# A graph layer and a Mamba block on one core: chunks written out, ScalarE's side work cut in smaller pieces

**Profile.** The page is one execution under the profiler, slowest core; times in us unless marked ns, Lnnn a source line. Parts: engine busy times, 40 slices in busy tenths (PEclk is TensorE's granted clock), DMA queues, the critical chain, the costliest instruction groups (busy, mean ns, idle before and its releaser), DMA issues.

```text
span 2417.5 us, 39735 instructions
## 1 busy us (share of the span) xinstructions
PE 1942.8 (80%) x9224; PEld 1296.0 (54%) x9224; DVE 2213.0 (92%) x2548; ACT 1300.4 (54%) x2300; POOL 1676.1 (69%) x1395
## 2 busy tenths in 40 slices
PE   6998968897889879896989698977988676766666
PEld 5776625554556446554555365645655443434444
DVE  5687449999999999999999999999999999999996
ACT  0111257556665656564755666565656575656432
POOL 1111158878787878787877788787878797788763
PEclk9999979998999989997999799988999798877567
DMA  8999425762486146723575257615772144111110
GB/s 315 392 416 414 165 62 162 193 173 71 127 219 191 49 140 178 209 89 102 160 203 149 63 146 204 188 46 148 196 206 60 38 111 118 54 35 44 35 35 9
DMA packets 229805, 357.52 MB, mean 148 GB/s; under 512 B 27024, under 2 KB 147472, under 8 KB 224944
## 3 DMA queue, kind: packets, MB, share of 16 engines
q1 hardware_dynamic: 215584, 335.62, 46.1%
q10 hardware_dynamic: 13968, 19.16, 2.3%
HBM read 331.33 MB, written 23.34 MB: 147 GB/s over the span
## 4 chain that ended last, share of the span: by engine, by line
POOL 36%; issue 34%; DVE 6%; PE 2%; POOLq 1%; ACT 1%; DVEq 0%; ACTq 0%
POOL big L506 29%; DVE yT L1269 3%; POOL big L496 3%; POOL big L489 3%; DVE big L1259 2%; PE bank_t L1019 1%; POOLq L505 1%; PE bank_d L1036 1%; POOL xo L483 1%; POOL big L491 0%; PE bank_a L989 0%; ACT decay L707 0%; DVE big L1278 0%; POOL rstd L476 0%; PE bank_a L953 0%
## 5 line engine op out<-in xcount | busy, mean ns | idle before, releaser
L506 POOL TENSOR_TENSOR big<-big,bcast 128x512 f32<-128x512 f32 x1024 | 1299.5, 1278 | 416.6 <-DVE big L1259 413.2
L1259 DVE TENSOR_TENSOR_SCAN big<-decay,state,big 128x512 f32<-128x512 f32 x1024 | 1303.2, 1273 | 69.9 <-ACT decay L707 30.4
L707 ACT ACTIVATE decay<-big,amat 128x512 f32<-128x512 f32 x1024 | 704.0, 690 | 805.8 <-DVE big L1259 794.1
L1019 PE MATMUL bank_t<-ident,big 128*128 128x128 f32 x4096 | 744.6, 311 | 410.5 <-DVE yT L1269 378.0
L1019 PEld LDWEIGHTS bank_t<-ident,big 128*128 128x128 f32 x4096 | 513.0, 156 | 879.1 <-DVE yT L1269 689.1
L1269 DVE SCALAR_TENSOR_TENSOR yT<-bank_t,ccol,yT 128x512 f32<-128x512 f32 x1024 | 741.5, 724 | 4.9 <-PE bank_t L1019 4.5
L926 PE MATMUL bank_g<-big,adj_r 128*128 128x256 f32 x1536 | 390.1, 388 | 0.0
L926 PEld LDWEIGHTS bank_g<-big,adj_r 128*128 128x128 f32 x1536 | 280.5, 195 | 53.5 <-issue 26.8
L953 PE MATMUL bank_a<-xlnT,win_c 128*128 (+1 forms) x512 | 294.4, 664 | 3.1 <-ACT big L640 2.1
L496 POOL TENSOR_TENSOR big<-big,th 128x512 f32<-128x512 f32 x128 | 163.3, 1276 | 33.6 <-ACT th L642 25.5
L468 POOL TENSOR_TENSOR ud<-ud,mhalf 128x1 f32<-128x1 f32 x32 | 17.6, 551 | 223.1 <-DVE ud L1196 223.1
(11 more groups left out here) (111 smaller groups left out, 1607.2 us busy)
## 6 DMA issues: line engine op xcount, KB each, us to landing
big<-in_adj SPq DMA_DIRECT2D x32, 2048.0 KB, 8.9
bcast<-b_scratch SPq DMA_DIRECT2D x256, 256.0 KB, 3.6
taps<-pre_scratch SPq DMA_DIRECT2D x224, 256.0 KB, 5.0
adj_r<-in_adjT SPq DMA_DIRECT2D x384, 128.0 KB, 3.0
big<-xw_scratch SPq DMA_DIRECT2D x384, 128.0 KB, 3.6
pre_scratch<-upre ACTq DMA_DIRECT2D x56, 256.0 KB, 6.0
adj_r<-in_adjT SPq DMA_DIRECT2D x32, 256.0 KB, 8.3
taps<-in_adjT SPq DMA_DIRECT2D x32, 256.0 KB, 8.9
```

What stands on the lines that cost most here:

```text
L506: nc.gpsimd.tensor_tensor(drive[:, unit % DRV_SLOTS, :], du[:, g * G + q, :], bcast[:, s % B_SLOTS, :], ALU.mult).then_inc(drive_ready, 1)
L707: nc.scalar.activation(decay[unit % DEC_SLOTS][:], delta[:, g * G + q, :], ACT.Exp, scale=amat[:, g * G + q, s:s + 1]).then_inc(decay_read ...
L1019: mm = nc.tensor.transpose(bank_t[b % T_BANKS][:, q * P:(q + 1) * P], hbuf[:, s % 2, q, b * P:(b + 1) * P], ident[:])
L1259: nc.vector.tensor_tensor_scan(hbuf[:, s % 2, q, :], decay[unit % DEC_SLOTS][:], drive[:, unit % DRV_SLOTS, :], state[:, s, g * G + q:g * ...
```

**Starting point.**

- median of 3 runs: 2420.31 us (2419.22 to 2421.89)
- profiled execution, its own time: 2419.3 us
- its span in the trace: 2417.5 us
- busy: VectorE (DVE): 2213.0 us, 92%
- busy: TensorE (PE): 1942.8 us, 80%
- busy: GpSimd (POOL): 1676.1 us, 69%
- busy: ScalarE (ACT): 1300.4 us, 54%

**Reference program.**

```python
a = adj + eye(N);  d = sum(a, 1) ** -0.5
x = x + relu((d[:, None] * a * d[None, :] @ layernorm(x)) @ W.T + b)
h = layernorm(x) @ W_fc1.T + b_fc1
u, z = split(h @ W_in.T)                        # 1024 channels each
u = silu(causal_conv_4_taps(u) + conv_b)
dt, B, C = split(u @ W_xproj.T)                 # 32, 16 and 16 columns
delta = softplus(dt @ W_dt.T + b_dt)
# per channel and per one of 16 states, along the rows:
h_t = exp(delta_t * A) * h_(t-1) + delta_t * u_t * B_t
y_t = sum over states of h_t * C_t
y = (y + u * D) * silu(z)
out = x + (y @ W_out.T) @ W_fc2.T + b_fc2
```

**Change tried.** The hardware loops over chunks 1 to 5 become Python loops, so that each chunk is written out. ScalarE's side work is split: a silu's tanh and half go in one unit and the `+ 1` in the next (`one_more`), a softplus's Abs and Relu in one unit and its Exp and Ln in the next (`softplus_log`). The tanh buffer `th` has two slots. The four low softplus tiles stand at units 102 to 111 in place of 100 to 106, and the table set of the logarithm stays loaded from there until the high softplus tiles of the next chunk are done. The second half of z moves from units 94 to 114 to units 86 to 98. The small projection (`dbc`) is summed up in the D bank, which the output products use, in place of an A bank. The graph layer's products and the rows' statistics stand at other units.

```diff
-Z_HIGH_AT = [94, 108, 112, 114]
-SKIP_AT = [[78, 86, 110, 117], [14, 21, 32, 42]]
-DBC_AT = [87, 88, 89, 90, 91, 91, 92, 93]
-C_AT = 98
-DT_LOW_AT = [100, 102, 104, 106]
+Z_HIGH_AT = [86, 94, 96, 98]
+SKIP_AT = [[78, 85, 110, 117], [14, 21, 32, 42]]
+DBC_AT = [90, 90, 91, 91, 92, 92, 93, 94]
+C_AT = 101
+DT_LOW_AT = [102, 105, 108, 111]
...
-X1_AT = [60, 61, 62, 115, 116, 117]
+X1_AT = [60, 61, 62, 122, 123, 124]
...
-ADJ_AT = [0] * ADJ_SLOTS + [x + 6 for x in GNN_AT[:NV - ADJ_SLOTS]]
+ADJ_AT = [4, 4, 4, 6, 6, 8, 8, 8] + [x + 6 for x in GNN_AT[:NV - ADJ_SLOTS]]
...
-        th = sb("th", T)
+        th = sb("th", 2, T)
...
-            with sp.Fori(1, NCH - 2) as k:
+            for k in range(1, NCH - 2):
                 chunk(k)
...
-            def halves(dst, bias, use, first=False):
+            held = {}
+
+            def halves(dst, bias, use):
                 src = take()
-                if not first:
-                    act.wait_ge(silu_done, use - 1)
-                nc.scalar.activation(th[:], src[:], ACT.Tanh, bias=bias, scale=0.5).then_inc(act_self, 1)
-                v = me.next()
+                if use > 2:
+                    act.wait_ge(silu_done, use - 2)
+                held["use"] = use
+                nc.scalar.activation(th[:, use % 2, :], src[:], ACT.Tanh, bias=bias, scale=0.5).then_inc(act_self, 1)
+                held["tanh"] = me.next()
                 nc.scalar.activation(dst, src[:], ACT.Identity, bias=bias, scale=0.5).then_inc(a_free, 1)
-                act.wait_ge(act_self, v)
-                nc.scalar.activation(th[:], th[:], ACT.Copy, bias=1.0).then_inc(tanh_ready, 1)
+            def one_more():
+                act.wait_ge(act_self, held["tanh"])
+                nc.scalar.activation(th[:, held["use"] % 2, :], th[:, held["use"] % 2, :], ACT.Copy, bias=1.0).then_inc(tanh_ready, 1)
...
                 nc.scalar.activation(delta[:, i, :], src[:], ACT.Relu, bias=bdt[:, i:i + 1]).then_inc(a_free, 1)
-                act.wait_ge(act_self, v)
+
+            def softplus_log(i):
+                act.wait_ge(act_self, held["abs"])
                 nc.scalar.activation(du[:, i, :], du[:, i, :], ACT.Exp, scale=-1.0).then_inc(act_self, 1)
                 act.wait_ge(act_self, me.next())
                 nc.scalar.activation(du[:, i, :], du[:, i, :], ACT.Ln, bias=1.0).then_inc(soft_ready, 1)
...
                     if y == DT_HIGH_AT[0]:
-                        log_tables()
                         act.wait_ge(drive_ready, k * UNITS + DRIVE_FREE)
                     softplus_terms(G + DT_HIGH_AT.index(y))
-                    if y == DT_HIGH_AT[-1]:
-                        tanh_tables()
+                if y - 1 in DT_HIGH_AT:
+                    softplus_log(G + DT_HIGH_AT.index(y - 1))
+                if y - 2 == DT_HIGH_AT[-1]:
+                    tanh_tables()
+                if y - 2 in Z_LOW_AT + Z_HIGH_AT or y - 1 in CONV_AT and not last:
+                    one_more()
...
+                if y + 1 == DT_LOW_AT[0]:
+                    log_tables()
                 if y in DT_LOW_AT:
                     if y == DT_LOW_AT[0]:
-                        log_tables()
                         act.wait_ge(drive_ready, k * UNITS + NS * G + DRIVE_FREE)
                     softplus_terms(DT_LOW_AT.index(y))
-                    if y == DT_LOW_AT[-1]:
-                        tanh_tables()
+                if y - 1 in DT_LOW_AT:
+                    softplus_log(DT_LOW_AT.index(y - 1))
...
             def dbc_product(k, i):
                 if i == 0:
-                    open_bank["dbc"] = fill_a()
+                    open_bank["dbc"] = fill_d()
...
                 if i == CT - 1:
-                    mm.then_inc(a_full, 1)
+                    mm.then_inc(d_full, 1)
```

More of the change, by code:

```diff
@@ L83 @@
 Z_LOW_AT = [22, 30, 40, 50]
-Z_HIGH_AT = [94, 108, 112, 114]
-SKIP_AT = [[78, 86, 110, 117], [14, 21, 32, 42]]
-DBC_AT = [87, 88, 89, 90, 91, 91, 92, 93]
-C_AT = 98
-DT_LOW_AT = [100, 102, 104, 106]
-GNN_AT = [0, 1, 2, 4, 4, 6, 7, 11, 11, 19, 19, 26, 28, 29, 29, 32, 33, 34, 34, 38, 38, 39, 41, 43, 43, 44, 46, 48, 49, 49, 51, 52,
-          59, 60, 61, 62, 64, 64, 66, 66, 69, 69, 71, 72, 73, 73, 75, 75, 76, 81, 82, 83, 83, 88, 97, 97, 99, 99, 101, 102, 103, 105,
-          105, 107]
+Z_HIGH_AT = [86, 94, 96, 98]
[3 more added lines that the diff above has]
+DT_LOW_AT = [102, 105, 108, 111]
+GNN_AT = [3, 4, 5, 7, 7, 11, 11, 13, 19, 19, 25, 28, 28, 29, 31, 33, 33, 34, 36, 38, 39, 39, 41, 43, 43, 44, 46, 48, 49, 49, 51, 52,
+          58, 58, 59, 61, 62, 64, 64, 66, 66, 69, 71, 72, 73, 73, 75, 75, 76, 81, 81, 82, 83, 100, 103, 104, 106, 107, 109, 109, 112,
+          113, 114, 115]
 assert len(GNN_AT) == NV and GNN_AT[NJ] > GNN_AT[NJ - 1] + 5
@@ L134, in a_uses @@
             uses.append(("conv", CONV_AT.index(x)))
-        if not last and x == DBC_AT[0]:
-            uses.append(("dbc", 0))
         if x in SKIP_AT[1]:
@@ L175 @@
 D_GROUP = TB + TB // 2
-D_PER = NG * D_GROUP
-D_BASE = D_GROUP
+D_PER = NG * D_GROUP + 1
+D_BASE = D_GROUP + 1
 def d_use(k, g, part, first, last):
@@ L495, in silu @@
                 pool.wait_ge(tanh_ready, use)
-                nc.gpsimd.tensor_tensor(dst, dst, th[:], ALU.mult).then_inc(silu_done, 1)
+                nc.gpsimd.tensor_tensor(dst, dst, th[:, use % 2, :], ALU.mult).then_inc(silu_done, 1)
             def drive_of(k, g, s, q):
@@ L536, in _ @@
             chunk(0, first=True)
-            with pool.Fori(1, NCH - 1) as k:
+            for k in range(1, NCH - 1):
                 chunk(k)
@@ L612, in conv_first @@
                 act.wait_ge(conv0_ready, i - G + 1)
-                act.wait_ge(silu_done, use - 1)
-                nc.scalar.activation(th[:], u[:, i, :], ACT.Tanh, bias=convb[:, i:i + 1], scale=0.5).then_inc(act_self, 1)
+                act.wait_ge(silu_done, use - 2)
+                nc.scalar.activation(th[:, use % 2, :], u[:, i, :], ACT.Tanh, bias=convb[:, i:i + 1], scale=0.5).then_inc(act_self, 1)
                 v = me.next()
@@ L617, in conv_first @@
                 act.wait_ge(act_self, v)
-                nc.scalar.activation(th[:], th[:], ACT.Copy, bias=1.0).then_inc(tanh_ready, 1)
+                nc.scalar.activation(th[:, use % 2, :], th[:, use % 2, :], ACT.Copy, bias=1.0).then_inc(tanh_ready, 1)
             def skip_first(q):
@@ L631, in in_out, with conv_out, dbc_out @@
                 act.dma_start(pre_dram[i * P:(i + 1) * P, bass.ds(k * T + TAPS - 1, T)], upre[:]).then_inc(pre_stored, 16)
-            def halves(dst, bias, use, first=False):
+            held = {}
+            def halves(dst, bias, use):
                 src = take()
-                if not first:
-                    act.wait_ge(silu_done, use - 1)
-                nc.scalar.activation(th[:], src[:], ACT.Tanh, bias=bias, scale=0.5).then_inc(act_self, 1)
-                v = me.next()
-                nc.scalar.activation(dst, src[:], ACT.Identity, bias=bias, scale=0.5).then_inc(a_free, 1)
-                act.wait_ge(act_self, v)
[L642 to L648, removed]
+                if use > 2:
+                    act.wait_ge(silu_done, use - 2)
+                held["use"] = use
+                nc.scalar.activation(th[:, use % 2, :], src[:], ACT.Tanh, bias=bias, scale=0.5).then_inc(act_self, 1)
+                held["tanh"] = me.next()
+                nc.scalar.activation(dst, src[:], ACT.Identity, bias=bias, scale=0.5).then_inc(a_free, 1)
+            def one_more():
+                act.wait_ge(act_self, held["tanh"])
+                nc.scalar.activation(th[:, held["use"] % 2, :], th[:, held["use"] % 2, :], ACT.Copy, bias=1.0).then_inc(tanh_ready, 1)
+            def conv_out(i, use):
+                halves(u[:, i, :], convb[:, i:i + 1], use)
+            def dbc_out(k, use):
+                act.wait_ge(d_full, use + 1)
                 act.wait_ge(b_stored, (k + 1) * 16)
-                nc.scalar.activation(dbc[0:E, :], src[0:E, :], ACT.Copy).then_inc(a_free, 1)
-                wait_taken()
+                nc.scalar.activation(dbc[0:E, :], bank_d[0][0:E, :], ACT.Copy).then_inc(d_free, 1)
+                act.wait_ge(d_free, use + D_BANKS)
                 act.dma_start(b_dram[bass.ds(k, 1)].rearrange("o s t -> (o s) t"), dbc[R:R + NS, :]).then_inc(b_stored, 16)
@@ L672, in softplus_terms @@
                 nc.scalar.activation(du[:, i, :], src[:], ACT.Abs, bias=bdt[:, i:i + 1]).then_inc(act_self, 1)
-                v = me.next()
+                held["abs"] = me.next()
                 nc.scalar.activation(delta[:, i, :], src[:], ACT.Relu, bias=bdt[:, i:i + 1]).then_inc(a_free, 1)
-                act.wait_ge(act_self, v)
+            def softplus_log(i):
+                act.wait_ge(act_self, held["abs"])
                 nc.scalar.activation(du[:, i, :], du[:, i, :], ACT.Exp, scale=-1.0).then_inc(act_self, 1)
@@ L750, in beside @@
                 if y == DBC_AT[-1]:
-                    dbc_out(k + 1)
```

(34 more changed lines are left out.)

**Estimate beforehand.** The prediction took VectorE to set the pace in the chunks, so only its idle time could be won. Decays 20, written-out chunks 8, setup 3, less 2 for new waits, gave 29 us: 2391 us, range 2376 to 2410.

**Outcome.** Change in run time: -1.8%.

The changed kernel takes 2375.89 us (median of 4 runs, 2374.14 to 2377.52) against 2419.76 us for the kernel before beside it: a ratio of 0.9817, 95% interval 0.9800 to 0.9834.

The account below looks back on a forecast made before the run.

Parts of the forecast that it names:

- VectorE sets the pace: In the chunks, VectorE is busy about 252.5 of every 260 us, so only its idle time can be won.
- the cut pieces fit into a unit: ScalarE's side work in pieces of two, about 1.3 us beside a 0.7 us decay, fits a unit of 1.84 us.
- the term for the decays: VectorE's waits for ScalarE's decays, laid to softplus bursts and table loads: 20 of 30.4 us won.
- Written-out chunks: At chunk edges, four or five waits of about 1.98 us for TensorE's transposes go: about 8 us won.
- The rival that all the time went into the loops: Written-out chunks alone give most of the 44 us, 2385 us or less, and decay waits shrink; no chance given.
- New waits for TensorE: The small projection in the D bank waits for the output's last addition: perhaps 0.3 us a chunk, 2 us lost.
- The setup: Before the chunks, the second tanh buffer removes waits for GpSimd, but TensorE's convolutions pace that stretch: 3 us won.
- The wait that would have made it slower: At seven chunk edges, late softplus pieces cost GpSimd its lead; VectorE waits about 6 us each, 42 us, 2433 us; slower 0.08.

**Why the prediction had the way right and the size too small.**

**The main cause.** ScalarE's decays are no longer late. VectorE's 30.4 us of waits for them went to zero, the largest part of the 43.9 us. The waits of the kernel before, placed by their unit, stand at three kinds of places.

- Beside the softplus tiles: 19.2 us in 30 waits. What made these decays late was a burst of four operations and a table load of 1.28 us beside it. With pieces joined and table loads put back into the units of the bursts, the changed kernel took 2401.3 us, 26 us more by its ratio, and 22.2 us of decay waits returned, all at softplus tiles (some 4 us more were a longer add of the graph layer). With only the pieces joined it took 2378.8 us, with only the loads back 2381.7 us. Either remedy is nearly enough by itself: a burst alone takes 2.33 us beside a decay of 0.62 us, 1.1 us over a unit of 1.84 us, and ScalarE's decays are about 1.7 us ahead of their scans (in the kernel before, the decay that ended at 1067.50 us was scanned from 1069.17 us); burst and load together take 4.36 us from decay to decay, 2.5 us over.
- Behind the last z tile of each chunk: 9.5 us in eight waits. There ScalarE waited 1.9 us in most chunks for GpSimd to free the one tanh buffer, and the decay behind it came late (timelines of ScalarE and VectorE, kernel before):

```profile
1366.75 0.69 ACT L638 ACTIVATE th<-bank_a,bin_c 128x512 f32<-128x512 f32 x1 [1.89 <-POOL big L496]
...
1369.35 1.28 DVE L1259 TENSOR_TENSOR_SCAN big<-decay,state,big 128x512 f32<-128x512 f32 x1 [0.90 <-ACT decay L707]
```

The changed kernel has its last z tiles two units apart as before, at 96 and 98 in place of 112 and 114, and with two buffers ScalarE does not wait for GpSimd there. With one buffer put back it waits again, 23.8 us in 23 waits, though VectorE then pays for it through TensorE. How much of the 9.5 us the new places of the tiles would have won without the second buffer, no run shows.
- At other units: 1.7 us in six waits, 1.2 us of it eight units behind the loop's four edges.

**What the prediction had right.** It said that VectorE sets the pace, so that only its idle time can be won, and that the cut pieces fit into a unit. Both held in the main: VectorE has the same work after, and no decay wait was left. For the softplus bursts its 20 us are the right size, 19.2 us, but by luck: it laid all 30.4 us to the bursts and gave no reason for the third that it left out.

**The step that failed is the term for the decays.** The prediction took every decay wait for one of softplus bursts and table loads and counted 20 of the 30.4 us as won. It priced the second tanh buffer in the setup alone and put it at nothing in the chunks, where 9.5 us of the decay waits stood behind the wait for that buffer. All 30.4 us were won, which is 10.4 of the missing 15 us.

**Written-out chunks.** Forecast were 8 us, from four or five waits of 2 us at the edges of the hardware loop, where one chunk follows another. Written-out chunks alone, in the kernel before, won 13 us (2408.0 us, ratio 0.9947, interval 0.9930 to 0.9963). An edge stopped VectorE and ScalarE for about 2 us each, and some units behind it decays and transposes were late once more: the waits for transposes fell by 8.8 us and those for decays by 2.7 us. The rival that all the time went into the loops falls with the same run: 27.7 us of decay waits stayed. The Trainium skill, "Runtime: NRT & Kernel Launch", section "Instruction fetch mechanics", says that a taken branch out of the prefetched window makes the engine fetch the target's page before it goes on. A stop of about 2 us at the edges is in line with that; no run here parts the fetch from the rest of the loop's end.

**New waits for TensorE.** Forecast was 0.3 us a chunk, 2 us in all, by the small projection in the D bank. Measured are two waits a chunk, 1.09 and 0.54 us. The larger one came from a z product at unit 86, for which no A bank was free yet: two units later it was gone and the kernel took 2368.4 us (ratio 0.9779). The smaller one stayed, and whether it is the D bank's no run shows. These waits ate what the edges gave: VectorE's waits for transposes were 14.1 us before and are 14.8 us after, where the forecast had 6 us won.

**The setup.** Forecast were 3 us, the first scan came 5.0 us earlier. Of these, 4.4 us lie in the last stretch, behind the graph layer's first add, and 3.4 us came from the second tanh buffer; with one buffer the changed kernel took 2399.2 us, 23 us more, since in the chunks too ScalarE then waits for GpSimd, empties its banks late and holds up TensorE. The other 0.6 us lie ahead of that add, where two kernels with the same setup differed by 3.8 us.

**What was not seen.** The graph layer's add on VectorE fell by 4.3 us in all, as it moved in time (below). And a wait costs more than its length: in a plain unit scan and accumulation take 1.27 + 0.72 us in a pitch of 1.84 us, so each of two neighbours hides 0.08 us of the other, which a wait between them loses. Some 43 fewer waits give about 3 us, an estimate from these rows; the profile has VectorE's busy time 8.3 us lower, 4.0 us more than the add explains.

**The sum** from the two traces: decays 30.4, setup 5.0, add 4.3, hidden overlap about 3, waits for VectorE's own statistics 1.2, transposes -0.7: 43 us of the 45.2 us between the two spans. Against the forecast's terms that is 10.4 us more from the decays, 2 us more from the setup and some 8.5 us that it did not have (add, overlap, statistics), less 6.7 us for the transposes: 14 of the missing 15 us. The wait that would have made it slower, GpSimd out of its lead at the chunks' ends, did not come: VectorE's waits for the drive, 24.2 us, are all three in the first chunk's first units.

**What to carry to other kernels.**

Where an engine feeds the pacing one through a few slots, add up all that stands between two of its deliveries and compare it with the pacing engine's time for a unit and the lead (how far ahead of its use a delivery ends); here side work was nearly free up to that sum, and what went past it showed up as a wait. Before a sum of waits is priced under one name, place each of them: here a third of the waits for one engine came from another cause than the rest. Undo two remedies together as well as one by one: each alone can look worthless. When a product is moved, look at which engine must first empty the bank that it needs.

**What the runs showed of the hardware.**

VectorE's add of two SBUF tiles took 0.68 us in some places and up to 1.78 us in others. In the kernel after it started within 0.02 us of a GpSimd product, and it was that product that grew, to 1.82 us from its mean of 1.28 us. The timelines of VectorE and GpSimd there, and of both in the changed kernel with the table loads put back, where the add began 0.22 us into a product and the product that came next grew:

```profile
1340.19 0.68 DVE L1229 SCALAR_TENSOR_TENSOR x<-x,xin 128x512 f32<-128x512 f32 x1
```
```profile
1340.17 1.82 POOL L504 TENSOR_TENSOR big<-big,bcast 128x512 f32<-128x512 f32 x1
```
```profile
1343.50 1.60 DVE L1233 SCALAR_TENSOR_TENSOR x<-x,xin 128x512 f32<-128x512 f32 x1
```
```profile
1343.28 1.26 POOL L504 TENSOR_TENSOR big<-big,bcast 128x512 f32<-128x512 f32 x1
...
1344.51 1.71 POOL L504 TENSOR_TENSOR big<-big,bcast 128x512 f32<-128x512 f32 x1
```

By these rows one of the two waits for the other. The Trainium skill, "SBUF — State Buffer", section "Who interferes with whom", states that a VectorE instruction with two SBUF inputs contends with a GpSimd instruction that reads SBUF. The pair of 0.68 and 1.82 us agrees, and so does the add of 1.60 us. Joining the softplus and silu pieces, or loading the tables again, moved the second add of a chunk against GpSimd's products and made it 1.44 or 1.60 us, 0.76 or 0.92 us more. That is more than the 0.5 and 0.7 us by which a chunk grew in these two runs, so the two steps by themselves cost even less than the times say.
